# A state-space and local-attention block: the second pair's convolution as taps on DVE, two diagonals on DVE, and a new order of calls

### Which function is being tuned?

```python
# x: (32, 256, 128); six modulation vectors per item from silu(c) @ wmod
h = layernorm(x) * (1 + ca) + sa
x = x + ga * ssm(h)                      # two sequences at a time, 256 inner channels
x = x + gb * ffn(layernorm(x) * (1 + cb) + sb)   # two layers of local attention and GELU MLP

def ssm(h):
    u, res = split(h @ W_in)
    u = silu(depthwise_conv(u, conv_w, 4 taps, causal) + conv_b)
    delta_r, B, C = split(u @ W_x)       # 64, 16, 16 columns
    delta = softplus(delta_r @ W_dt + b_dt)
    for n in range(16):                  # a scan over the sequence for every state n
        h_n[t] = exp(delta[t] * A[n]) * h_n[t-1] + delta[t] * B[t, n] * u[t]
        y[t] += h_n[t] * C[t, n]
    return ((y + u * D) * silu(res)) @ W_out
```

### What does the change do?

The second pair's `u` is now a plain product, and the convolution is done by the same calls as for the first pair. Two of the eight diagonals are made on DVE. The first late load is issued ahead of the scans and they are spaced otherwise. The orders of calls change on all engines, in the scans and in the attention loop. The core of the diff:

```diff
-            (w_conv[:, :, :], a["conv_w"].partition_broadcast(128)),     # load, 512 KB written
+                for dst, src in itertools.islice(late, 2):                # before the rows of pair 0
+                    sp.dma_start(dst, src).then_inc(s_late, 16)
-                        if pair * STATE + n >= 2:
-                            for dst, src in itertools.islice(late, 1):
+                        if pair * STATE + n >= 6:
+                            for dst, src in itertools.islice(late, 1 if pair == 0 and n < 12 else 2):
...
-            def fold_taps():                                              # GpSimd
-                pool.tensor_tensor(w_conv[:, :, :], w_conv[:, :, :],
-                                   w_in[:, 0:INNER].unsqueeze(2).broadcast_to([128, INNER, TAPS]),
-                                   ALU.mult).then_inc(taps_done, 1)
...
-                    if f:                                                 # ScalarE, head_silu
-                        act.wait_ge(u_done[1], f * 2 + k + 1)
-                        act.activation(us[f][:, k, :], head_banks(f, h)[k][:, :], ACT.Silu,
-                                       bias=conv_b[:, k:k + 1]).then_inc(us_done[1], 1)
-                        continue
+                    act.wait_ge(cv_done[h][k], (f + 1) * (TAPS - 1))
+                    act.activation(seqs(us[f][:, k, cols_of(f, h)]), cv[f][:, k, seqs_of(f, h), :],
                                    ACT.Silu).then_inc(us_done[h], 1)
...
+            def spread_b(f, q):                                           # DVE
+                diag_of(dve, f, q)
...
             scan(0, 2)                                                    # DVE's order
+            scan(0, 3)
             head_norm(1, 1)
-            scan(0, 3)
             scan(0, 4)
             scan(0, 5)
+            head_conv(1, 1, 0, 1)
+            head_conv(1, 1, 0, 2)
+            head_conv(1, 1, 1, 1)
+            head_conv(1, 1, 0, 3)
+            head_conv(1, 1, 1, 2)
+            head_conv(1, 1, 1, 3)
             scan(0, 6)
...
             scan(1, 1)
+            spread_b(1, 1)
             scan(1, 2)
...
             tail_residual(0)
+            spread_b(1, 3)
             scan(1, 10)
...
-            def conv_u(k, back):                                          # TensorE
-                last = pe.matmul(seqs(head_banks(1, 1)[k][:, :])[:, :, back:], w_conv[:, k * 128:(k + 1) * 128, tap],
-                                 seqs(h_mod[:, :])[:, :, 0:SEQ - back], start=(back == 0), stop=(back == TAPS - 1),
...
             spread_product(0, 5)                                          # TensorE's order
+            head_u(1, 1)
-            conv_u(0, 0)
-            conv_u(0, 1)
             spread_product(0, 6)
-            conv_u(0, 2)
-            conv_u(0, 3)
-            conv_u(1, 0)
-            conv_u(1, 1)
-            conv_u(1, 2)
-            conv_u(1, 3)
...
-                    value_rows(b + 2, 0)                                  # TensorE, attention loop
-                    value_rows(b + 2, 1)
-                    scores_near(b + 2)
-                if has(b + 1):
-                    values(b + 1, 0, 1)
-                    turn_probs(b + 1, 1, 1)
+                if b >= 1 and has(b):
+                    turn_probs(b, 1, 0)
+                if b >= 1 and has(b + 1):
+                    value_rows(b + 1, 1)
+                if b >= 1 and has(b):
+                    values(b, 0, 1)
+                if b >= 1 and has(b + 1):
+                    scores_near(b + 1)
+                if b >= 1 and has(b - 1):
+                    gate_rows(b - 1, 0)
+                if b >= 1 and has(b):
+                    turn_probs(b, 1, 1)
```

More of the change, by code:

```diff
@@ L60 @@
 FIRST_OUT = ITEMS - BATCH
-SLOTS = range(ITEMS + 1)
+SLOTS = range(-1, ITEMS + 2)
 QK_SCALE = 8.0
@@ L179, in block_kernel @@
         s_mod = sem("s_mod")
-        taps_done = sem("taps")
         last_weighed = sem("last_weighed")
-        diag_done, bt_made, bt_done, duT_made, duT_done, made_done = [
-            sem(n) for n in "diag bt_made bt duT_made duT peBu".split()]
+        mask_made, bt_made, bt_done, duT_made, duT_done, made_done = [
+            sem(n) for n in "diag_mask bt_made bt duT_made duT peBu".split()]
+        diag_done = [sem(f"diag{i}") for i in range(2)]
         skip_scaled = sem("skip_scaled")
@@ L251, in block_kernel @@
             du.append(esb(f"du{i}", [128, HALVES, TOK]))
-        duT = [cv.rearrange("p k b s -> p k (b s)"),
-               w_conv.rearrange("p c k -> p (c k)").rearrange("p (k n) -> p k n", k=HALVES)]
+        duT = [buf.rearrange("p k b s -> p k (b s)") for buf in cv]
         dA = [esb(f"dA{i}", [128, 2, HALVES, SEQ]) for i in range(DECAYS)]
@@ L415, in row_freed, with diag_of @@
                 eng.wait_ge(hc_done, weighed_before(g) + 1)
+        def diag_of(eng, f, q):
+            group = f * (STATE // SPREAD) + q
+            eng.wait_ge(bt_done, f + 1)
+            if group < 2:
+                eng.wait_ge(mask_made, 1)
+            if group == 1:
+                eng.wait_ge(s_mod, 3)
+            if group >= 2:
+                eng.wait_ge(made_done, SPREAD * (group - 1) - 1)
+            eng.tensor_tensor(diag[group % 2][:, :, :], diag_mask[:, :].unsqueeze(1).broadcast_to([128, 16, 64]),
+                              bt[:, 4 * q:4 * q + 4, :].rearrange("p n t -> p (n t)").unsqueeze(2)
+                              .broadcast_to([128, 16, 64]), ALU.mult).then_inc(diag_done[group % 2], 1)
         def turned_banks(pair):
@@ L644, in _ @@
             head_keep(0)
-            fold_taps()
+            make_table(0, 0)
+            make_table(0, 1)
+            make_table(1, 0)
             head_delta(0, 0, 0)
             head_delta(0, 0, 1)
-            make_table(0, 0)
             head_delta(0, 1, 0)
             head_delta(0, 1, 1)
-            make_table(0, 1)
+            make_table(1, 1)
             spread_b(0, 0)
             spread_b(0, 1)
-            make_table(1, 0)
             weigh(0, 0)
@@ L711, in _ @@
             for b in SLOTS:
-                if has(b + 1):
[L713 to L726, removed]
+                if b >= 1 and has(b):
+                    scale_key(b, 0)
+                    add_rotated(b, 1, 0)
+                if b >= 1 and has(b - 2):
+                    norm_rest(b - 2)
+                if b >= 1 and has(b):
+                    add_rotated(b, 1, 1)
+                    newton(b, 1)
+                    scale_key(b, 1)
+                if b >= 1 and has(b + 2):
+                    shift_rest(b + 2)
+                if b >= 1 and has(b + 1):
+                    add_rotated(b + 1, 0, 0)
+                    add_rotated(b + 1, 0, 1)
+                    newton(b + 1, 0)
         @block.scalar
@@ L868, in keep_b @@
                 act.wait_ge(bt_made, f + 1)
-                after(act, diag_done, (STATE // SPREAD + 1) * f)
+                for tile in diag_done:
+                    after(act, tile, STATE // SPREAD // 2 * f)
                 act.activation(bt[:, :, :].rearrange("p n t -> p t n"),
@@ L1058, in _ @@
             head_x(1, 1)
+            keep_x(1)
             decay(0, 2)
@@ L1116, in _ @@
             squares(0, 1, 0)
+            squares(0, 1, 1)
+            norms(0, 0)
             keep_y(LAST)
-            squares(0, 1, 1)
+            keep_query(0, 0)
             keep_v(0, 0)
-            norms(0, 0)
-            keep_query(0, 0)
+            keep_v(0, 1)
             squares(1, 0, 0)
-            keep_v(0, 1)
             norms(0, 1)
@@ L1128, in _ @@
             keep_query(0, 1)
+            tail_rstd(LAST)
             norms(1, 0)
-            tail_rstd(LAST)
+            keep_key(0, 1)
             exps(0, 0, 0)
-            keep_key(0, 1)
+            exps(0, 0, 1)
             squares(1, 1, 0)
-            exps(0, 0, 1)
             squares(1, 1, 1)
+            exps(0, 1, 0)
+            exps(0, 1, 1)
+            keep_key(1, 0)
             keep_query(1, 0)
-            exps(0, 1, 0)
-            keep_key(1, 0)
-            exps(0, 1, 1)
+            norms(1, 1)
@@ L1140, in _ @@
             keep_v(1, 0)
             keep_v(1, 1)
-            norms(1, 1)
             for b in SLOTS:
-                if has(b - 1):
+                if b >= 1 and has(b - 2):
+                    gelu_rows(b - 2, 2)
+                    act.preload_act_table_set("natural_log_exp_and_others")
+                if b >= 1 and has(b):
+                    exps(b, 0, 0)
+                if b >= 1 and has(b + 1):
+                    squares(b + 1, 0, 0)
+                if b >= 1 and has(b - 1):
+                    keep_heads(b - 1, 1)
@@ new lines, in _ @@
+                if b >= 1 and has(b + 1):
+                    squares(b + 1, 0, 1)
+                if b >= 1 and has(b):
+                    keep_key(b, 1)
+                    exps(b, 0, 1)
+                if b >= 1 and has(b + 1):
+                    norms(b + 1, 0)
```

(144 more changed lines are left out.)

216 lines of the change are left out of this document (73 added, 143 removed).

### Where does the old version spend its time?

How to read it: one execution, slowest core, us unless ns; L and a number is a source line. 1 busy time by engine, 2 the same in 40 slices (tenths; PEclk the granted TensorE clock), 3 DMA queues, 4 the chain that set the end, 5 groups by cost and what they waited for, 6 DMA issues and landing times.

```text
span 341.6 us, 11047 instructions; the slowest of 8 cores (334.4 to 341.6 us)
## 1 busy us (share of the span) xinstructions
PE 309.7 (91%) x4461; PEld 245.5 (72%) x4461; DVE 259.7 (76%) x457; ACT 246.5 (72%) x495; POOL 201.9 (59%) x241
## 2 busy tenths in 40 slices
PE   8899969999799899697899999999999999998984
PEld 6686756678688577465677787887778878786863
DVE  0557854497999789689899789798897988975622
ACT  2757860778477647378497979989889898896743
POOL 5029965789999999964757455365462762620000
PEclk9899998999999999899899999999999999999999
DMA  7925593142342232000000000000000000000000
GB/s 129 216 63 102 178 197 93 50 101 72 66 106 85 83 86 86 0 1 3 0 3 2 2 4 0 2 2 3 1 2 2 1 2 4 18 2 16 2 15 16
DMA packets 15330, 15.52 MB, mean 45 GB/s; under 512 B 5409, under 2 KB 10127, under 8 KB 15279
## 3 DMA queue, kind: packets, MB, share of 16 engines
q1 hardware_dynamic: 14679, 14.55, 16.9%
q0 software_dynamic: 304, 0.13, 0.5%
q10 hardware_dynamic: 296, 0.13, 0.1%
HBM read 14.35 MB, written 0.59 MB: 44 GB/s over the span
## 4 chain that ended last, share of the span: by engine, by line
PE 47%; issue 19%; ACT 14%; POOL 12%; DVE 7%; POOLq 0%; ACTq 0%; DVEq 0%
POOL hst L564 9%; PE bank L1879 7%; PE dbu L1919 5%; PE bank L2020 4%; PE dbu L1814 3%; ACT pr L984 3%; PE dbu L2104 3%; PE bank L2086 3%; PE bank L2039 3%; PE bank L1845 3%; PE bank L1688 3%; PE dbu L1981 2%; ACT vs L974 2%; ACT vs L975 2%; PE bank L2047 1%
## 5 line engine op out<-in xcount | busy, mean ns | idle before, releaser
L1276 DVE TENSOR_TENSOR_SCAN hst<-dA,dbu 128x1024 f32<-128x1024 f32 x32 | 71.7, 2274 | 20.5 <-PE dbu L1814 19.4
L564 POOL TENSOR_TENSOR hst<-hst,cs 128x1024 f32<-128x1024 f32 x30 | 74.3, 2501 | 8.3 <-DVE hst L1276 8.2
L608 POOL TENSOR_TENSOR rot_a<-rot_a,rot_b 128x512 f32<-128x512 f32 x32 | 40.6, 1283 | 20.7 <-DVE rot_b L1370 20.5
L984 ACT ACTIVATE pr<-dbu,nb,rn 128x128 f32<-128x128 f32 x128 | 48.1, 463 | 2.1 <-DVE nb L1397 1.2
L753 ACT ACTIVATE dA<-delta,a_neg 128x510 f32<-128x510 f32 x64 | 41.5, 709 | 9.4 <-DVE hst L1276 8.1
L1879 PE MATMUL bank<-wqkv,hT 128*128 128x512 f32 x144 | 45.2, 431 | 2.8 <-DVE rot_b L1370 1.5
L1845 PE MATMUL bank<-ident,hst 128*128 128x128 f32 x256 | 34.4, 282 | 6.5 <-issue 3.9
L1845 PEld LDWEIGHTS bank<-ident,hst 128*128 128x128 f32 x256 | 28.7, 144 | 11.0 <-issue 6.1
L1879 PEld LDWEIGHTS bank<-wqkv,hT 128*128 128x128 f32 x144 | 25.3, 192 | 8.1 <-ACT hT L927 1.9
L935 ACT ACTIVATE sqk<-bank 128x512 f32<-128x512 f32 x32 | 19.3, 603 | 11.9 <-PE bank L1879 11.6
L1365 DVE TENSOR_TENSOR rot_a<-bank,tables 128x512 f32<-128x512 f32 x32 | 21.9, 686 | 4.8 <-ACT sqk L935 4.6
(11 more groups left out here) (204 smaller groups left out, 699.0 us busy)
## 6 DMA issues: line engine op xcount, KB each, us to landing
cs<-c_scratch SPq DMA_DIRECT2D x32, 256.0 KB, 3.5
wqkv_whole<-in_wqkv SPq DMA_DIRECT2D x2, 768.0 KB, 7.0
w_whole<-in_w SPq DMA_DIRECT2D x2, 341.0 KB
w_conv<-in_conv_w SPq DMA_DIRECT2D x1, 512.0 KB, 9.7
wo<-in_wo SPq DMA_DIRECT2D x1, 512.0 KB
out<-so SPq DMA_DIRECT2D x4, 128.0 KB, 1.8
xin<-in_x SPq DMA_DIRECT2D x2, 128.0 KB, 3.3
w_in<-in_W_in SPq DMA_DIRECT2D x1, 256.0 KB, 6.1
```

The lines of the kernel that those rows point to most:

```text
L564: pool.tensor_tensor(tile, tile, seqs(cs[g % ROWS][:, :]).unsqueeze(2).broadcast_to([128, 2, HALVES, SEQ]), ALU.mult).then_inc(hc_done, 1)
L608: pool.tensor_tensor(rot_a[t][:, c, :], rot_a[t][:, c, :], rot_b[t][:, c, :], ALU.add).then_inc(add_done, 1)
L984: last = act.activation(pr[hp][:, k, :], sc[hp][:, k * 128:(k + 1) * 128], ACT.Exp, scale=rn[e % 2][t][:, h:h + 1], bias=nb[hp][:, k:k + 1])
L1276: dve.tensor_tensor_scan(hst[n % RING][:, :, :, :].rearrange("p b k s -> p (b k s)"), dA[g % DECAYS][:, :, :, :].rearrange("p b k s -> p ( ...
```

### How long did it take before?

| stretch of the span, us | PE busy | DVE busy | ACT busy | POOL busy |
|---|---|---|---|---|
| whole, 341.6 | 309.7 | 259.7 | 246.5 | 201.9 |
| 35 to 139, the scans (104) | 93.5 | 82.7 | 65.6 | 93.8 |
| 190 to 212, attention loop (22) | 21.26 | 19.09 | 19.50 | 11.41 |

### Faster or slower?

New time over old: 0.9878, so faster.

The five runs of the changed kernel took 340.66, 359.27, 340.42, 336.92 and 337.62 us; the second ran on a lowered TensorE clock and is left out of the ratio. The ratio to the kernel before is 0.9878, with a 95% interval from 0.9832 to 0.9923. On the median before, 342.51 us, that is 338.3 us, 4.2 us less, where about 8 less was forecast.

The account below looks back on a forecast made before the run. The scan stage was taken as bound by TensorE from 48 to 62 us and GpSimd from 75 us, the attention loop by TensorE. 342.5 less about 8, half convolution hole and half diagonals, gave 334.5 us, between 329.5 and 340.

Parts of the forecast that it names:

- The sign and the range: Whole kernel: faster by over 0.5% with 0.88, within 0.5% 0.07, slower 0.05; between 329.5 and 340 us.
- the gap in front of the ninth scan: Scan stage, 48 to 62 us, TensorE full: removing the convolution there was to give half of the stage's 8 us.
- The feared other side: Six taps delay scans 6 and 7, loop order adds 0.5 us an item: near 345 us; slower had 0.05.
- the one wall of the gap: Second pair's convolution, 8.9 us of matmuls in TensorE's queue with the spread products; next scan waits 6.83 us.
- The moved diagonals: Scan stage: two diagonals leave GpSimd (2.50 and 1.92 us) for DVE (1.25 us each), giving half of 8 us.
- The busy times: Scan stage after the change: about 89 us on GpSimd, 89 on DVE and 87 on TensorE.
- the idle time: GpSimd in the scan stage: 10 us idle before, 6 to 7 us counted on after, making the stage about 96 us.
- The small terms: Start: perhaps 0.5 us won with a 512 KB load gone; attention loop: zero, within 2 us over eight items.

### Why was the prediction right in its direction and twice too large?

The main cause of the gain is that the taps on DVE and GpSimd's new order took away two walls that stood at the same place, in front of the ninth scan. With the taps alone the kernel kept its time (ratio 1.0035), with everything but the taps it was slightly slower (1.0057), and with the taps plus only GpSimd's new order in the first pair it ran at 0.9836, which the interval doesn't separate from the whole change's 0.9878.

- **The sign and the range held, the range in part by luck.** The forecast was 334.5 us, 8 less than before, between 329.5 and 340; measured is a ratio of 0.9878, 338.3 us or 4.2 less. It lies inside because two misses partly cancel: the gap in front of the ninth scan gave more than forecast, and the second pair took time where it was to give some. The feared other side, taps that hold up the scans and a loop 0.5 us slower per item, did not come. In the loop the first four items took 22.05 us each instead of 21.85, and later ones made that up: from its first table load to its fifteenth the loop took 139.3 us against 139.2.
- **The convolution was taken as the one wall of the gap, and that step failed.** The forecast read the 6.83 us wait of a scan as the price of 8.9 us of matmuls in TensorE's queue. That wait had a second owner: with the matmuls gone TensorE waited 4.50 us for a diagonal, since GpSimd had a table and two diagonals in a row behind the seventh weighing. The forecast counted the gap as 4 us. With both walls gone the ninth scan started 6.9 us earlier (57.8 against 64.7 us), so the number was too small, and it needed the new order, which the forecast had given no value.
- **The moved diagonals were to bring 4 us, and no run shows a gain from them.** With the diagonals back on GpSimd the ratio was 0.9802, against 0.9878 with overlapping intervals. The forecast took GpSimd, full from 75 us on, as the limit, and read DVE's room from the mean of the whole stage (82.7 of 104 us). In the second pair DVE had less: between 105 and 135 us of the kernel before it was busy for 26.49 us of 30, and GpSimd for all 30. Moved there, the diagonals cost 1.48 and 2.56 us and not 1.25, and a low part of weights of 1.73 us came into the same stretch through the new order.
- **The second pair lost 3.2 us that no term had.** The 25th to the 32nd scan took 21.3 us instead of 18.1. The taps don't do this: with them and GpSimd's order alone the stretch took 18.2 us, and with everything but the taps 20.8. At a granted clock of 1.00 it took 20.8 us in the changed kernel, 20.7 with the diagonals back on GpSimd, about 20.3 to 20.5 with the low part early and 19.2 with both. So the two pieces of DVE work together account for 1.6 us, a lower clock on three cores for some more, and 1.1 us are not explained. The mean span over the executions of each kernel was 333.7 us with the diagonals back and 333.2 with both, against 333.1, so undoing these steps gained nothing that could be measured; the handover behind grew by 2.6 and 1.8 us.
- **The busy times came out, the idle time did not.** Forecast for the stage were 89 us on GpSimd, 89 on DVE and 87 on TensorE. From the first to the last scan (medians of the cores) they were busy for 88.1, 89.8 and 88.8 us. The forecast then let GpSimd's idle time shrink from 10 us to 6 or 7, as a guess, and this is the term that made the gain twice too large: in that stretch it was 8.9 us before and 9.4 after. So GpSimd's 3.9 us of saved work shortened the scans by 2.9 us, from 100.8 to 97.9, and not by 8. Where two full engines share the pace, a sum by engine says nothing on waits.
- **The small terms held, and one was missing.** The first scan starts 0.5 us earlier, 32.5 against 33.0, as forecast (the forecast's sum of 8 us left this half out), and the attention loop came out at zero. The handover between scans and loop, which had no term in the sum, is 1.4 us shorter (53.4 against 54.8 us); which part of the new orders does it was not isolated.

What stays open is the share of the late loads, two of which now go ahead of the scans and which were not tried alone, and that of the orders of TensorE, DVE and ScalarE. The kernel with the taps and GpSimd's order has none of them, its ninth scan starts 3.2 us later than the changed kernel's (61.0 against 57.8 us), its last scans take 3.1 us less (18.2 against 21.3 us), and its whole time can't be told from the changed kernel's.

### What carries over to other kernels?

A long wait that ends with one engine may have a second owner who would end it at the same moment; ask of each queue when it could have delivered the next thing, had the first one not been there. Before work is moved from a full engine to another, read the other's room in the same stretch and not in the mean of a stage: here 26.49 of 30 us were taken, and 4.4 us off GpSimd were 4.0 us onto DVE. A sum of busy times can come out and the forecast still miss: here the idle time, 8.9 and 9.4 us, was the term to read from the queues. A change of place and a change of order are one change when the second opens what the first relieves, so each alone can measure as nothing.

### What did the runs show of the hardware?

- **DVE and GpSimd hold each other up on two-input operations from SBUF.** A product of 1024 elements took DVE 1.25 us in the kernel before, where it started as GpSimd's weighings ended; the diagonal that GpSimd then started beside it took 2.50 us where a later one took 1.92. In the changed kernel the same instruction took 3.15 us at 84.74 us, started inside two of GpSimd's weighings, which kept their 2.34 us each. In the third line it is the other way round: DVE's first moved diagonal starts at 92.19 us, inside two weighings that then take 5.66 us instead of 4.69:

```profile
46.07 4.69 POOL L560 TENSOR_TENSOR hst<-hst,cs 128x1024 f32<-128x1024 f32 x2
82.12 4.69 POOL L560 TENSOR_TENSOR hst<-hst,cs 128x1024 f32<-128x1024 f32 x2
90.22 5.66 POOL L560 TENSOR_TENSOR hst<-hst,cs 128x1024 f32<-128x1024 f32 x2 [3.15 <-issue]
```

  The time from the 13th to the 17th scan, with the 3.15 us instruction in it, rose from 13.9 to 15.5 us. The second diagonal, 2.56 us, stood beside weighings as well. The six taps have one input in PSUM and took 0.71 us each, between 46.65 and 50.90 us, beside weighings of their usual 2.34 us (the first line). The Trainium skill, "SBUF — State Buffer", section "Who interferes with whom", says that a DVE instruction with two SBUF inputs contends with a GpSimd instruction that reads SBUF, and that one with at most one SBUF input, outside the 2-port modes, does not. The traces agree with both halves: 3.15 us instead of 1.25 with two SBUF inputs, and 0.71 us beside undisturbed weighings with one.
- **A lower granted clock lengthens the same eight scans.** From the 17th to the 25th scan the changed kernel's cores took 21.5 and 21.6 us at a mean granted clock of 0.92, 23.2 us (two cores) at 0.85 and 24.7 to 24.9 us (four cores) at 0.79; these are mixtures of the 2.4 and 1.2 GHz levels. On the slowest core the clock was 0.66 between 90 and 105 us. The 24 bias matmuls in that window span 4.65 us in the chain of that core, 2.55 us on the slowest core of the kernel before at a clock of 1.00, and a scan behind them waited 3.36 us. The eight cores had 0.66 to 0.89 in that window, and 0.80 to 1.00 before. In the 15 us ahead of it TensorE was busy for 11.56 to 12.80 us, and for 12.42 to 12.45 before. That fits a clock that falls where TensorE was less busy, but it isn't shown: one core with 11.73 us kept 0.89, and one of the kernel before with 12.45 us had 0.80.
